# Quarter 13 of the heads' attention: normalised as it is split, in a two-layer attention kernel

## The edit

Quarter 13 joins the set of normalised quarters, so that its low halves move to VectorE, its units' exponential comes ahead of the high half of the unit before on ScalarE, and its spreading matmuls and the product's raw evacuation fall away. The wait ahead of the projection is rewritten, as a half's two quarters may now be of two kinds.

```diff
-NORMED = range(3, 11)
+NORMED = (3, 4, 5, 6, 7, 8, 9, 10, 13)
...
                 def proj_piece(piece):
                     _, b, half, o = piece
                     if o == 0:
-                        pe.wait_ge(att_lo, PV0_RAW_NO[("pv0", b, PAIRS * QUARTERS - QUARTERS + 2 * half + 1)] + 1)
+                        for q in range(PAIRS * QUARTERS - QUARTERS + 2 * half, PAIRS * QUARTERS - QUARTERS + 2 * half + 2):
+                            if q in NORMED:
+                                pe.wait_ge(evacuated, EVAC_NO[("pv0", b, q)] + 1)
+                            else:
+                                pe.wait_ge(att_lo, PV0_RAW_NO[("pv0", b, q)] + 1)
```

## The program it belongs to

```python
def _L0_conv_ref(x, norm_w, norm_b, qkv_w, qkv_b, proj_w, proj_b):
    xn = group_norm(x, norm_w, norm_b)
    qkv = jnp.einsum('oc,bchw->bohw', qkv_w, xn).reshape(B, 3 * C, T) + qkv_b[None, :, None]
    qkv = qkv.reshape(B * heads, 3 * ch, T)
    q, k, v = jnp.split(qkv, 3, axis=1)
    w = jnp.einsum('bct,bcs->bts', q * scale, k * scale)
    w = jax.nn.softmax(w.astype(jnp.float32), axis=-1).astype(qkv.dtype)
    a = jnp.einsum('bts,bcs->bct', w, v)
    h = jnp.einsum('oc,bchw->bohw', proj_w, a.reshape(B, C, H, W)) + proj_b[None, :, None, None]
    return x + h

def _L1_conv_ref(x, gn_gamma, gn_beta, q_w, q_b, k_w, k_b, v_w, v_b, proj_w, proj_b):
    hn = group_norm(x, gn_gamma, gn_beta)
    q, k, v = (conv1x1(hn, m, n).reshape(b, c, h * w) for m, n in ((q_w, q_b), (k_w, k_b), (v_w, v_b)))
    attn = jax.nn.softmax(jnp.einsum('bci,bcj->bij', q, k) * scale, axis=-1)
    out = conv1x1(jnp.einsum('bcj,bij->bci', v, attn).reshape(b, c, h, w), proj_w, proj_b)
    return x + out
```

## The kernel as it stood

| | |
|---|---|
| three runs | 2762.03, 2768.70, 2768.77 us, median 2768.7 |
| profiled execution | 2769.54 us |
| its span in the profile | 2767.7 us, granted clock 0.979 |
| TensorE | 2582.0 us busy (93%) |
| VectorE | 1849.7 us (67%) |
| ScalarE | 1835.9 us (66%) |
| GpSimd | 1238.5 us (45%) |
| low half of a unit on VectorE (L1055) | x320, mean 1423 ns |
| low half of a unit on GpSimd (L1363) | x256, mean 2142 ns |
| spreading matmuls (L721) | x512, 43.3 us busy |
| chain of waits, by engine | PE 67%, DVE 14%, DMA 7%, ACT 6%, issue 4%, POOL 3% |

### Its profile

One profiled execution on the slowest core, in us unless ns is written; L12 is line 12 of the kernel. 1 busy time (PEld: TensorE's weight loads), 2 busy tenths in 40 slices (PEclk: granted clock), 3 DMA queues, 4 the chain that ended last, 5 costly groups with the idle time before them and its releaser, 6 DMA issues.

```text
span 2767.7 us, 60044 instructions
## 1 busy us (share of the span) xinstructions
PE 2582.0 (93%) x24704; PEld 1591.8 (58%) x24704; DVE 1849.7 (67%) x3456; ACT 1835.9 (66%) x2585; POOL 1238.5 (45%) x891
## 2 busy tenths in 40 slices
PE   8788899999999899999999999998999999999798
PEld 5455454665556565566546655565545665466446
DVE  4587577775767667675777757676676756776424
ACT  3766777666876678666876668766786667866341
POOL 3503664156622665235642566226652366414330
PEclk9988899999999999999999999999999999999899
DMA  6978897879778987788877897788967898778603
GB/s 197 177 147 179 159 188 142 157 150 195 144 149 158 176 182 139 138 171 170 174 143 153 155 195 145 151 155 172 180 137 139 165 175 176 140 126 158 153 16 77
DMA packets 1324529, 429.28 MB, mean 155 GB/s; under 512 B 1249120, under 2 KB 1297632, under 8 KB 1320800
## 3 DMA queue, kind: packets, MB, share of 16 engines
q1 hardware_dynamic: 1321616, 420.20, 77.5%
q10 hardware_dynamic: 2640, 5.24, 0.5%
HBM read 99.51 MB, written 23.07 MB: 44 GB/s over the span
## 4 chain that ended last, share of the span: by engine, by line
PE 67%; DVE 14%; DMA 7%; ACT 6%; issue 4%; POOL 3%; SPq 0%; ACTq 0%; DVEq 0%
PE work L664 37%; PE work L747 10%; PE scores L699 8%; PE scores L664 8%; DMA probs_t<-probs_hl 6%; DVE small L1033 5%; DVE probs_hl L1055 3%; ACT probs L894 2%; ACT probs_hl L908 2%; DVE work L1095 1%; PE work L853 1%; PE work L721 1%; DVE small L1038 1%; POOL g L1368 1%; ACT staging L927 1%
## 5 line engine op out<-in xcount | busy, mean ns | idle before, releaser
L894 ACT ACTIVATE probs<-scores,small 128x1024 f32<-128x1024 f32 x576 | 689.5, 1197 | 556.4 <-DVE small L1038 555.1
L1033 DVE TENSOR_REDUCE small<-scores 128x1 f32<-128x1024 f32 x576 | 700.2, 1216 | 459.3 <-PE scores L699 260.7
L1368 POOL TENSOR_TENSOR nat<-staging,nat 128x512 f16<-128x512 f32 x192 | 269.7, 1405 | 684.6 <-ACT nat L930 684.0
L1363 POOL TENSOR_TENSOR probs_hl<-probs,probs_hl 128x1024 f16<-128x1024 f32 x256 | 546.4, 2142 | 60.1 <-ACT probs_hl L908 59.2
L1055 DVE SCALAR_TENSOR_TENSOR probs_hl<-probs,small,probs_hl 128x1024 f16<-128x1024 f32 x320 | 455.2, 1423 | 17.5 <-ACT probs_hl L908 17.5
L699 PE MATMUL scores<-nat 64*128 64x512 f16 x3072 | 385.0, 385 | 34.3 <-ACT probs L894 33.3
L747 PE MATMUL work<-probs_t,nat 128*64 128x256 f16 x6144 | 370.0, 278 | 43.3 <-DMA probs_t<-probs_hl 43.2
L664 PE MATMUL work<-z,wqkv_pair 128*128 128x512 f16 x1536 | 360.2, 388 | 30.3 <-POOL z L1399 21.5
L908 ACT ACTIVATE probs_hl<-probs,small 128x1024 f16<-128x1024 f32 x320 | 363.9, 1137 | 30.5 <-DVE small L1051 30.5
L747 PEld LDWEIGHTS work<-probs_t,nat 128*64 128x64 f16 x6144 | 340.2, 112 | 71.6 <-issue 41.3
L664 PE MATMUL work<-probs_t,att_u 128*128 128x128 f16 x6144 | 353.9, 219 | 12.8 <-ACT staging L927 7.4
(11 more groups left out here) (112 smaller groups left out, 2602.9 us busy)
## 6 DMA issues: line engine op xcount, KB each, us to landing
wide<-w_wide SPq DMA_DIRECT2D x23, 1024.0 KB, 6.1
wide<-x SPq DMA_DIRECT2D x21, 1024.0 KB, 5.8
y<-x_z SPq DMA_DIRECT2D x32, 512.0 KB, 4.4
wqkv_pair<-w_pairs SPq DMA_DIRECT2D x31, 512.0 KB, 5.0
probs_t<-probs_hl SPq DMA_TRANSPOSE x576, 4.5
z_staging<-x SPq DMA_DIRECT2D x32, 256.0 KB, 3.7
att_u<-x SPq DMA_DIRECT2D x16, 512.0 KB, 4.9
wqkv_pair<-w_pairs SPq DMA_DIRECT2D x31, 256.0 KB, 3.9
```

The costliest lines, as they stand in the source:

```text
L894: nc.scalar.activation(probs32[k % P32_SLOTS], scores[:, k % BANKS0, :, :].rearrange("p a t -> p (a t)"), ACT.Exp, bias=exp_bias[:, k % BA ...
L1033: v.tensor_reduce(neg_max[:, k % BANKS0:k % BANKS0 + 1], scores[:, k % BANKS0, :, :], AX.XY, ALU.max, negate=True).then_inc(neg_max_done, 1)
L1363: g.tensor_tensor(probs_lo[k % BOTH_SLOTS], probs32[k % P32_SLOTS], probs_hi[k % BOTH_SLOTS], ALU.subtract).then_inc(lo_by_gpsimd, 1)
L1368: g.tensor_tensor(split_home(piece, 1), stg[:, STAGE_NO[piece] % 2, :], split_home(piece, 0), ALU.subtract).then_inc(split_done, 1)
```

## Timing with the edit

The kernel now needs 1.1% more time.

| | before | after |
|---|---|---|
| median | 2768.8 us | 2799.0 us |
| five runs | 2762.0 to 2773.4 us | 2794.8 to 2802.7 us |
| ratio | | 1.0113, 95% interval 1.0101 to 1.0126 |
| span of the profiled execution | 2767.7 us | 2793.0 us |

The account below looks back on a forecast made before the run. It took TensorE (93% busy) to bound the kernel, so its idle time around slots 58 to 67 counts. 7 periods x 1.7 us = +12 us, partly hidden by later waits: +10 us, so 2779 us, between 2758 and 2795 us.

Parts of the forecast that it names:

- Slower, as the transpose binds and comes later: At quarter 13's product: the transpose of its last unit ends the wait and comes later; slower by over 0.3%, chance 0.52.
- The last unit's low half ends at about 1597 us instead of 1595.7 us: Quarter 13's last unit: its high half waits behind the next exponential to about 1594.4 us, so VectorE's low half ends later.
- 1 to 3 us more, say 1.7 us, at quarter 13: Time added at quarter 13 in a period by the later transpose of its last unit: 1 to 3 us, taken as 1.7.
- later too: Quarter 13's unit before the last: it also comes later and pushes the queue; no size of its own given.
- In each of seven periods: The quarter 13 loss of 1.7 us counted once in each of seven periods: 7 x 1.7 = +12 us.
- Later waits hide a little: Waits after quarter 13 absorb a little of the +12 us, which leaves +10 us.
- ScalarE's last chunk of z0 (the next image's input) is pushed back by 1 us: On ScalarE, the last z0 chunk comes 1 us later, as the high half ends only at about 1594.4 us.
- The eight matmuls that spread the inverses are off the path: On TensorE: dropping them frees 0.7 us a quarter, little of it on the path, as they ran during the transpose wait.
- The other side: Transpose does not bind; freed GpSimd gives TensorE 2 to 3 us a period, about 2750 us; faster by over 0.3%: 0.22.

## Afterwards

### Why the prediction had the direction and missed the size

The main cause of the 30 us: the low halves of quarter 13's last two units come later on VectorE than they did on GpSimd, and so the transpose that the quarter's product waits for starts later. Times here are counted from a mark in each period, the scales of the next image that GpSimd computes in slot 53. GpSimd had finished the low half of slot 61's unit at 42.4 us. On VectorE it ends at 45.7 us, although the high half it needs was ready at 38.8 us: in VectorE's program it stands behind the evacuation of layer 1's product, which waits for TensorE, and behind a row maximum. About 0.9 us of the delay is that this low half took 2.14 us where slot 62's took 1.28 us. Slot 62's low half, behind it on VectorE, ends at 48.7 us instead of 46.7 us. SyncE's queue, held up by slot 61's transpose, the weights and a store, adds 0.6 us, so the last transpose starts at 49.3 us instead of 46.8 us. It takes 8.79 us instead of 8.06 us, and the product starts at 58.2 us instead of 55.0 us. With the same instructions placed earlier on VectorE and ScalarE the kernel took 2774.1 us instead of 2799.0 us (1.0028 of before).

Point by point:

- Slower, as the transpose binds and comes later: right. Both traces have the transpose as the last wait before the product. With the load of weights moved behind it the kernel after took 2770.2 us, and that wait was gone from six of the seven periods with a next image (0.41 us was left in the other).
- The last unit's low half ends at about 1597 us instead of 1595.7 us: about right. It ended 1.9 us later than before against the mark, 1.3 us was said.
- 1 to 3 us more, say 1.7 us, at quarter 13: this is the step that failed, a term that was mis-sized. It was 3.3 us in the period read, in three parts, and 3.1 us in the mean of the six middle periods. The last unit's own low half was 1.9 us late, where 1.3 us was said. The unit before was to be "later too" and to push the queue, which was given no number and had 0.4 us left in the sum. In the trace it released the transpose: slot 61's low half ended 45.7 us after the mark, its transpose took 1.98 us to issue, the weights 0.92 us, the store 0.43 us, and only at 49.3 us did the last transpose start, 0.6 us after its own low half was done. The transfer, counted as unchanged, took 8.79 us instead of 8.06 us, 0.7 us more.
- In each of seven periods: the eighth, which has no next image, lost 1.6 us too; its wait for the transpose went from 5.06 to 7.89 us.
- Later waits hide a little: in the middle periods they hid nothing. From the mark to layer 1's scales in slot 14 of the next period six of them grew by a mean of 3.3 us, where the product was 3.1 us late in the mean. In the last period the product began 2.6 us later, and 1.0 us of that was hidden.
- ScalarE's last chunk of z0 (the next image's input) is pushed back by 1 us: right, it ended 1.05 us later. But what reached TensorE was another sum. Its wait for the chunk grew by 1.4 us (3.46 instead of 2.06 us): VectorE's cast ended only 0.4 us later, as it took 0.42 us where it had taken 1.87 us beside a low half of GpSimd, and GpSimd's low half of the chunk took 2.13 us instead of 1.15 us beside VectorE's. The prediction did not have that 1.0 us. Behind the transpose this cost nothing more. With the load moved in both kernels the later chunk, with the slower matmuls behind it, was what remained: 0.0069, about 19 us.
- The eight matmuls that spread the inverses are off the path: right for the kernels as they were, where TensorE did it while it waited for the transpose. It is on the path when that wait is gone (0.5 us from its start to that of the product).
- The other side, that a freed GpSimd would bring TensorE 2 to 3 us a period: did not happen. GpSimd had 58 us less to do and handed on the last chunk 1.4 us later, for the two reasons above.

Most of the loss is the low halves' move and not normalising: with only the low halves of slots 61 and 62 on VectorE and the quarter left raw the kernel took 2786.9 us (1.0070 of before), with only those of 58 and 59 it took 2775.7 us (1.0036). The second was not foreseen; in its trace slot 61's low half ends 0.9 us later on GpSimd and the product begins 9.1 us after the last transpose instead of 8.2 us; the profiled run shows 3 of the 10 us. Normalising has a part that was not measured alone: with the quarter raw the last transpose started at 48.1 us, with it normalised at 49.3 us. The earlier placement took away the place on VectorE and the contention with GpSimd together. That the place costs without the contention is seen in the raw quarter: there slot 61's low half took 1.22 us on VectorE and still ended 44.5 us after the mark, 2.1 us later than on GpSimd. What remains when the steps are placed earlier (0.0028) shows in the queue: the last transpose starts at 47.2 us although its low half is done at 45.4 us, as it stands behind the weights, which wait for ScalarE's last chunk of z0.

### What to carry to other kernels

Before work is moved to an engine with idle time, look for what stands ahead of it in that engine's program order: VectorE was busy 67% of the time, and the low half put behind its wait for a product ended 3.3 us later than on GpSimd. Where many transfers share one issuing queue, follow the one before the one that binds as well, with the issue times in between, since a late small one holds up all behind it. And size a term from several periods; the one I read had the shortest wait of the six, so the gain of moving the load was put at half its size or less.

### What the runs showed of the hardware

A DMA transpose held the issuing queue for long: 1.98 us on SyncE for slot 61's transpose, a median of 2.0 us over the 576 of the kernel before, and the longest 6.7 us. The Trainium skill, "DMA: Bandwidth & Descriptors", section "Issuing engines are not separate DMA queues", says that the time to initiate a DMA is usually small relative to the DMA itself. Here it was not small: with the weights' 0.92 us and the store's 0.43 us it came to 3.3 us beside the 8.79 us of the last transpose, and held that transpose 0.6 us beyond its own low half.

VectorE and GpSimd slowed one another where both read the on-chip memory (SBUF). A unit's low half on VectorE took 2.14 us (slot 61's) when GpSimd's low half of a z0 chunk had begun 0.1 us before it, and slot 62's took 1.28 us when VectorE began 0.2 us before GpSimd; then GpSimd's took 2.13 us instead of 1.16 us. The Trainium skill, "SBUF — State Buffer", section "Who interferes with whom", says that a VectorE instruction with two inputs in SBUF and a GpSimd instruction that reads it exclude one another, and that the one that starts first keeps the other waiting. The trace agrees.

TensorE's clock was not the same after equal waits. After 2.06 us of idle time the twelve matmuls took 4.45 us in three of the six middle periods of the kernel before and 2.76 us in the other three. After 3.46 us with the load moved they took 5.30 us in four of six, at a granted clock of 0.50 in the window read, which is 1.2 GHz; in the kernel before with the load moved they took 2.76 us in five of six, at 1.00 in the window read, which is 2.4 GHz. In the slow periods the matmuls so took 1.7 to 2.5 us more. Where the transpose bound behind them, that cost nothing: in the kernel before the product started at 55.0 us with the slow matmuls and at 55.1 us with the fast ones in two neighbouring periods.
